# A decoder layer's self-attention scores: key stacks of 64 rows, and of 128 rows with one half zero

## The diff under test

Each head of the pair gets a key buffer of its own over all 128 rows, in which the other head's 64 rows are zero. `kza` holds the keys of the first head in rows 0 to 63 and is one buffer, in columns that the cross-attention's keys take only at the end; `kzb` holds those of the second head in rows 64 to 127, and is doubled as `kt` was. GpSimd zeroes the three buffers once. The copy of a key stack is two ScalarE instructions, and the score products run over 128 rows of `qt`.

```diff
@@ -165,7 +165,8 @@
         sk = x1("sk", [P, T, 2, 4, D1], F32R)
 
         qt = [x1("qt0", [P, T * P], F32R), at("qt1", [P, T * P], F32R, base + KEEP + 65536 - 4096)]
-        kt = [x1("kt0", [P, T * P], F32R), at("kt1", [P, T * P], F32R, base + KEEP + 65536 - 2048)]
+        kza = at("kza", [P, G // 2, B * S2], F32R, base + KEEP)[:, :, (CT - 1) * P:]
+        kzb = [x1("kzb0", [P, T, P], F32R)[:], at("kzb1", [P, T, P], F32R, base + KEEP + 65536 - 2048)[:]]
         zsum, zinv = nrm[:, 8:24], nrm[:, 24:32]
         kss, kpw, wqk = nrm[:, 32:40], nrm[:, 40:48], nrm[:, 48:49]
         nwt = nrm[:, 50:52]
@@ -291,6 +292,7 @@
         v_low = sem("v_low")
         dve_passed, pool_passed = sem("dve_passed"), sem("pool_passed")
         pstack = sem("pstack")
+        key_zeros = sem("key_zeros")
         stacked = sem("stacked")
         b0_full = sem("b0_full")
         b0_free = sem("b0_free")
@@ -495,6 +497,8 @@
                 wa_low(pair[1] + 2)
             for n in range(6, 3 * C):
                 wa_low(n)
+            pool.wait_ge(gemm_done, T)
+            pool.memset(kza.bitcast(F32), 0.0).then_inc(key_zeros, 1)
             context_low(0, 0)
             for c in range(C):
                 pool.wait_ge(wk_high, c + 1)
@@ -577,6 +581,8 @@
 
             pool.wait_ge(qkv_out, 3 * T)
             stack(0)
+            for keys in kzb:
+                pool.memset(keys.bitcast(F32), 0.0).then_inc(key_zeros, 1)
             head_bias(0, 0)
             head_bias(1, 1)
             pool.wait_ge(b0_full, 2)
@@ -765,7 +771,12 @@
             def copy_stack(n, k, e):
 
                 act.wait_ge(b0_full, n + 1)
-                act.activation((qt, kt)[k][e][:], bank[0][:], ACT.Copy).then_inc(b0_free, 1)
+                if k == 0:
+                    act.activation(qt[e][:], bank[0][:], ACT.Copy).then_inc(b0_free, 1)
+                else:
+                    rows = bank[0][:].rearrange("p (t q) -> p t q", q=P)
+                    act.activation(kza[0:P // 2, :, :], rows[0:P // 2], ACT.Copy)
+                    act.activation(kzb[e][P // 2:, :, :], rows[P // 2:], ACT.Copy).then_inc(b0_free, 1)
 
             def transposed_out(i, u):
 
@@ -838,6 +849,7 @@
                 values_out(1)
 
             copy_stack(0, 0, 0)
+            act.wait_ge(key_zeros, 3)
             copy_stack(1, 1, 0)
             act_body(0, 0, first=True)
             with act.Fori(0, CT // 2 - 1) as j:
@@ -1693,15 +1705,15 @@
             def pe_body(i, odd, first=False, last=False):
                 def scores(u):
                     e, hd, b = u // 4, u // 2 % 2, u % 2
-                    d = slice(4 * D1 * hd, 4 * D1 * (hd + 1))
                     to = bank[1 + u % 2]
+                    keys = kzb[e] if hd else kza
                     if u % 4 == 0:
                         pe.wait_ge(b0_free, i * 6 + 4 if e else 2 if first else i * 6 + 1)
                     if not (first and u < 2):
                         pe.wait_ge(mx_done, i * 16 + (2 * u - 2))
-                    pe.matmul(to[:, 0:P], qt[e][d, b * S:b * S + P], kt[e][d, b * S:b * S + P], start=True, stop=True)
-                    pe.matmul(to[:, P:KQ], qt[e][d, b * S + P:b * S + S], kt[e][d, b * S:b * S + S],
-                              start=True, stop=True).then_inc(sc_done, 1)
+                    pe.matmul(to[:, 0:P], qt[e][:, b * S:b * S + P], keys[:, 2 * b, :], start=True, stop=True)
+                    pe.matmul(to[:, P:KQ].rearrange("p (t q) -> p t q", q=P), qt[e][:, b * S + P:b * S + S],
+                              keys[:, 2 * b:2 * b + 2, :], start=True, stop=True).then_inc(sc_done, 1)
 
                 def context_half(n, cs):
 
```

## The computation

```python
def _L1_attn_ref(hidden_states, w_attn, b_attn, w_proj, b_proj):
    qkv = hidden_states @ w_attn + b_attn
    q, k, v = jnp.split(qkv, 3, axis=-1)          # each to (B, S, H=32, D=16)
    ...
    scores = jnp.einsum('bqhd,bkhd->bhqk', q, k) * SCALE
    bias = slopes[:, None, None] * rel[None, :, :]
    scores = jnp.where(causal[None, None], scores + bias[None], -jnp.inf)
    attn = jax.nn.softmax(scores, axis=-1)
    out = jnp.einsum('bhqk,bkhd->bqhd', attn, v).reshape(B, S, HIDDEN)
    return out @ w_proj + b_proj
```

## Where the time went without the edit

| what | value |
|---|---|
| median of 3 runs | 854.33 us (853.19 to 855.08) |
| span of the profiled execution | 851.6 us |
| score matmuls L1702, 64 of them: first and last start | 139.9 and 327.7 us |
| TensorE busy, 210 to 230 us | 19.74 of 20 us, granted clock 1.00 |
| VectorE busy, same stretch | 16.15 of 20 us |
| ScalarE busy, same stretch | 14.40 of 20 us |
| GpSimd busy, same stretch | 11.48 of 20 us |
| shares of the chain that ended last | PE 70%, DVE 14%, issue 5%, ACT 4% |

### Its profile

One profiled execution on the slowest core, in us unless ns is written; L12 is line 12 of the kernel. 1 busy time (PEld: TensorE's weight loads), 2 busy tenths in 40 slices (PEclk: granted clock), 3 DMA queues, 4 the chain that ended last, 5 costly groups with the idle time before them and its releaser, 6 DMA issues.

```text
span 851.6 us, 14978 instructions
## 1 busy us (share of the span) xinstructions
PE 767.3 (90%) x4637; PEld 629.6 (74%) x4639; DVE 647.7 (76%) x1662; ACT 466.6 (55%) x1065; POOL 344.7 (40%) x329
## 2 busy tenths in 40 slices
PE   4639598999999997779999999999999999999876
PEld 3428386777777775657888888888888888888765
DVE  5985732888888886676897877978879788788665
ACT  2333042777677675246656666666566665766410
POOL 1558154554455543343343414433244333422231
PEclk9858697999999998898999999999999999999988
DMA  8601110000000012101111011110111101020001
GB/s 310 225 26 73 48 63 0 13 15 2 12 12 12 12 50 88 31 18 50 51 51 50 1 49 49 49 49 0 49 49 49 29 20 49 0 99 27 13 1 50
DMA packets 21828, 39.36 MB, mean 46 GB/s; under 512 B 1760, under 2 KB 6368, under 8 KB 21792
## 3 DMA queue, kind: packets, MB, share of 16 engines
q1 hardware_dynamic: 21792, 38.91, 13.3%
HBM read 37.86 MB, written 1.05 MB: 46 GB/s over the span
## 4 chain that ended last, share of the span: by engine, by line
PE 70%; DVE 14%; issue 5%; ACT 4%; POOL 1%; DVEq 0%; POOLq 0%; ACTq 0%
PE bank L1536 19%; PE bank L1538 17%; PE bank L1537 17%; PE bank L1834 6%; PE bank L1662 2%; PE bank L1672 2%; DVE ptl L1376 2%; PE bank L1702 2%; ACT wqh L858 1%; PE bank L1805 1%; PE bank L1687 1%; PE bank L1703 1%; PE bank L1728 1%; ACT px L896 1%; DVE px L1361 1%
## 5 line engine op out<-in xcount | busy, mean ns | idle before, releaser
L896 ACT ACTIVATE px<-px,small 128x512 f32<-128x512 f32 x128 | 91.5, 717 | 122.0 <-DVE small L1361 122.0
L1376 DVE TENSOR_TENSOR ptl<-bank,pth 128x512 fp32r<-128x512 f32 x128 | 82.3, 684 | 8.1 <-ACT pth L902 7.0
L608 POOL TENSOR_TENSOR wol<-stg,woh 128x512 fp32r<-128x512 f32 x32 | 40.5, 1299 | 117.9 <-ACT woh L864 117.9
L1361 DVE CUSTOM_DVE_ANT_0 px<-bank,mk 128x512 f32<-128x512 f32 x128 | 82.8, 683 | 0.9 <-PE bank L1538 0.9
L623 POOL TENSOR_TENSOR small<-small,half 128x4 f32<-128x4 f32 x32 | 36.1, 1129 | 110.8 <-DVE small L1341 110.7
L1536 PE MATMUL bank<-ptl,vh 128*128 128x256 f32 x256 | 74.8, 292 | 3.5 <-issue 1.9
L785 ACT ACTIVATE rowp<-rowp,nrm 128x128 f32<-128x128 f32 (+1 forms) x128 | 57.3, 448 | 31.9 <-DVE nrm L1262 31.8
L1834 PE MATMUL bank<-cst,px 128*128 128x128 f32 x512 | 70.3, 278 | 2.3 <-DVE px L1370 2.2
L1537 PE MATMUL bank<-pth,vl 128*128 128x256 f32 x256 | 72.2, 282 | 0.0
L1538 PE MATMUL bank<-pth,vh 128*128 128x256 f32 x256 | 72.2, 282 | 0.0
L902 ACT ACTIVATE pth<-bank 128x512 fp32r<-128x512 f32 x128 | 69.4, 597 | 2.3 <-PE bank L1834 1.4
(11 more groups left out here) (274 smaller groups left out, 2282.0 us busy)
## 6 DMA issues: line engine op xcount, KB each, us to landing
stg<-in_wqT SPq DMA_DIRECT2D x8, 1024.0 KB, 5.5
stg<-in_woT SPq DMA_DIRECT2D x8, 1024.0 KB, 5.1
waraw<-in_waT SPq DMA_DIRECT2D x1, 3072.0 KB, 15.5
ctxn<-in_ctx SPq DMA_DIRECT2D x2, 1024.0 KB, 14.2
ctr<-in_ctxT SPq DMA_DIRECT2D x8, 256.0 KB, 2.6
wkraw<-in_wkT SPq DMA_DIRECT2D x1, 2048.0 KB, 7.7
wvraw<-in_wvT SPq DMA_DIRECT2D x1, 2048.0 KB, 7.8
m<-in_m0T SPq DMA_DIRECT2D x1, 1024.0 KB, 5.5
```

Of the source, the lines that this page charges most:

```text
L608: pool.tensor_tensor(wol[:, j, :], stg[:, j, :], woh[:, j, :].bitcast(F32), ALU.subtract)\
L896: act.activation(px[k][:], px[k][:], ACT.Exp, scale=-1.0, bias=xmx[:, k:k + 1], accum_out=xz[:, k:k + 1]).then_inc(s_exp, 1)
L1361: dve.tensor_tensor_reduce(px[k][:], bank[at_bank + q][:], mk[:, q, :], -1.0, 3e38, ALU.add, ALU.min, xmx[:, k:k + 1]).then_inc(s_max, 1)
L1376: dve.tensor_tensor(ptl[:, :, cols], bank[2 + q][:].rearrange("p (k q) -> p k q", q=P), pth[:, :, cols].bitcast(F32), ALU.subtract).then_i ...
```

## On the chip

New time over old: 0.9902, so faster.

| what | before | after |
|---|---|---|
| median | 854.12 us (853.19 to 855.08) | 844.79 us (842.45 to 846.71) |
| ratio, 95% interval | | 0.9902 (0.9872 to 0.9931) |
| span of the profiled execution (its own time) | 851.6 us | 840.6 us (842.45 us) |
| first to last start of the first score matmul | 139.9 to 327.7, 187.7 us | 138.9 to 318.1, 179.2 us |

The change is faster by 9.3 us, 1.0%, with 840 us predicted. The stretch of the scores is 8.5 us shorter. The two profiled executions differ by 11.0 us (the one after is the fastest of its four); the other 2.5 us lie ahead of the stretch (1.0 us) and behind it (1.5 us), where the change touches nothing but GpSimd's zeroing and the first key copy. What they come from was not traced.

What follows compares the result with a forecast made beforehand. TensorE was taken to bound the self-attention stage, with VectorE close behind: 24 us saved, less 6 to 9 for VectorE's work and the copies, less 1 for the start, about 14.5 us, so 840 us, range 832 to 848.

Steps and rivals of the forecast that it cites:

- First step: TensorE's two score matmuls and first context matmul, all over 128 rows: some 0.37 us less a unit, 24 us in 64.
- Second step: VectorE's work and ScalarE's further key copies in the self-attention stage: 6 to 9 us taken off TensorE's 24 us.
- The copies: 16 key copies on ScalarE, each made two instructions of 0.6 us: 9.6 us more, partly in slack.
- The start: GpSimd's zeroing ahead of the self-attention stage: delays its start by perhaps 1 us.
- The way to a slower kernel: Self-attention stage: surplus not from the rows, TensorE gains nothing, copies cost 9.6 us and start 1 us: 865 us; slower 0.04.

## Looking back

### Why the prediction was right in direction and mechanism, and too high in size

**The main cause of the gain** is that TensorE no longer changes between products of 128 and of 64 rows. Before, the two score matmuls and the context matmul behind them carried the chain 0.25 + 0.17 + 0.43 us a unit, now 0.12 + 0.17 + 0.24. Before, the weight load at each change of row count started together with its own matmul (302.32 us for the context product); now it starts 0.12 us ahead, beside the score product. With the key copy split in two and the rows left at 64, the kernel took 852.06 us, 0.9985 of the kernel before: without the rows there is no gain of this size. No run had products of 64 rows throughout; that the changes cost the time, and not the 64 rows as such, is read from the loads.

**First step that was mis-sized: what TensorE saves.** The prediction took 0.37 us a unit, 24 us in all, with the two score matmuls and the context matmul behind them at the pace of the plain 128-row ones. Two of them came there. The second score matmul, over 256 columns, kept its 0.17 us. The saving is 0.32 us a unit, 20.5 us.

**Second step, the larger miss: what the others take back.** The prediction read VectorE's waits for TensorE over 30 units (6.3 us), spread them evenly, came to a floor of 2.79 us a unit and thought it would go lower; it took off 6 to 9 us for this and for the second copies. (24 less 6 to 9, less 1 for the start, is 14 to 17 us; it took 14.5, near the low end.) Measured, the stretch of the scores took 2.84 us a unit (179.2 us in 63 steps) and shrank by 8.5 us, so 12.0 of the 20.5 us went. The mean hid where the waits stood. In some 16.6 us of each body of eight units (23.6 us) VectorE had waited for TensorE for only 0.26 us already before the change; most of the waits stood in the other 7 us. After the change VectorE is busy 85% of the time from 165 to 315 us, and in each body for 16.1 us with only two pauses of more than 0.1 us (0.22 each): row sums, key sums, output rows and key rows come in a row beside the usual work. Of the eight steps from one unit's scores to the next in a body, four gained 0.31 to 0.35 us; two of the others waited for VectorE in this place (2.78 and 3.63 us where TensorE alone needs 2.16 and at most 3.18), two more lie around the end of the body (3.19 us, held by ScalarE, and 3.01, where 2.66 and at most 2.87 do).

The runs show it. With VectorE's low part of the exponentials halved, 0.23 us a unit, the kernel took 0.9798 of the time before in place of 0.9902, with ScalarE's work untouched; VectorE's run of work and the body shrank by the same 0.86 us. With the second key copy taken away alone it took 0.9901: the step that it held fell from 3.19 to 2.63 us, and the next one rose from 3.01 to 3.40 us, held by VectorE. With both of these and the key sum shortened it took 0.972, TensorE was busy 19.90 of 20 us, and a body was 2.57 us shorter than before the change, the full 0.32 us a unit. So the rest of the gain was lost mainly to VectorE's work; ScalarE's second copy holds one step in eight, and shows only once VectorE is relieved. Whether another order of the same work on VectorE would give the time back was not tried.

**The copies.** Half the partitions took 0.59 us each, as forecast from 0.60 us for the whole, and most of the further 9.5 us lay in slack: the same split at 64 rows lengthened the stretch of the scores by 1.0 us, and taking the second copies away shortened it by 1.1 us.

**The start.** One microsecond was taken off for GpSimd's zeroing. That the size is near is luck, for the zeroing was not on the path: the last of its three instructions (0.53 us each) ended at 137.2 us, and ScalarE's first key copy began at 137.67 after waiting for TensorE's transposes. The start is later by 0.7 us (4.62 us from the last piece of the query stack to the first score, 3.96 before), by the second half of that key copy.

**The way to a slower kernel** that was named, a surplus from something other than the rows, did not come: the surplus went with the rows.

What stays open is the first body. It gained 3.0 us of the 8.5 (26.5 to 23.5 us), more than the 2.6 us that the rows account for at full clock, where each of the next six kept 0.80 on average. TensorE was busy throughout from 140 to 150 us in both kernels, but its granted clock there had a mean of 0.53 of full speed before (0.50, the lower of its two levels, 1.2 GHz, up to 145 us; 0.55 behind) and of 0.76 after (0.51, then 1.00, the upper level, 2.4 GHz). At the lower level the three pieces of a unit took 0.40 + 0.32 + 0.72 us before and 0.11 + 0.32 + 0.43 after, so the rows save more there; how much of the 3.0 us this is, and how much the earlier rise of the clock, no run separates. The prediction counted neither. That body took 26.5 and 26.4 us in the two kernels with 64 rows and 21.5 to 23.5 us in the six with 128, each in one execution, but why the clock rises when it does was not tried.

### What to carry to other kernels

Count the changes of row count in a TensorE stream, not the rows: a product over half the rows between full ones left a weight load bare at each change, and padding it with zeros over 128 rows cost TensorE nothing here. Before banking such a gain where TensorE is the bound, look at the next engine's longest unbroken run of work within the loop body, not at its mean share: 85% busy on average hid 16 us in each body of 23 in which it had no slack at all. And two copies over halves of the partitions took twice as long as one over all of them (0.59 us each, against 0.60).

### What the runs showed of the hardware

The weight loads themselves took the same time, 0.18 to 0.19 us for 64 rows and for 128; what differs is when they start. In the stream of 128 rows the load of the next product starts while the matmul before it runs, 0.12 us ahead of its own matmul for the first context product (245.36 and 245.48 us); between two products of 64 rows it starts 0.06 us ahead (302.00 and 302.06 us). At a change of row count, in both directions, load and matmul start together (301.89 and 302.32 us), and the product behind the change takes 0.13 to 0.20 us more. The page TensorEngine Tiling (Array Packing) of the Trainium skill says under Key Properties that changing the tiling mode drains TensorE; this trace fits that, with 0.25 us for the 128-column product behind the change where it takes 0.12 us without one.

One VectorE instruction over half the columns (192 of 384) took a mean of 403 ns in place of 633, and a median of 359 in place of 559, so 64% and not 50%, and the key sum over an eighth of the columns 213 ns in place of 677.
